# VectorE's order in a scan step: the product with C before or after the expert group's addition

### What does this kernel compute?

```python
dA = jnp.exp(dt[..., None] * A)                     # 1024 channels, 16 states
dBx = dt[..., None] * Bm[:, :, None, :] * xs[..., None]
def step(h, inp):
    dA_t, dBx_t, C_t = inp
    h = dA_t * h + dBx_t
    y_t = jnp.einsum('bdn,bn->bd', h, C_t)
    return (h, y_t)
...
def mix(proj):                                      # 16 experts
    pe = jnp.einsum('nc,ech->neh', x, proj)
    return jnp.einsum('ne,neh->nh', w, pe).reshape(B, T, H)
q, k, v = (mix(q_proj), mix(k_proj), mix(v_proj))
```

### What was edited?

In each step of VectorE's program the addition of the expert group is issued behind the product with C. In steps 24 to 27 one level of the routing (`choose(..., 4 * (s - 24) + 3)`) is issued between the scan's side and the product, as before, and no longer has the addition ahead of it.

```diff
@@ -1303,13 +1303,13 @@
                         scan(b, s)
                     if 24 <= s < 28 and real(b - 1):
                         choose(b - 1, 4 * (s - 24) + 2)
-                    m, g = group_at(b, s - 1) if s else (b - 2, STEPS - 1 - QS)
-                    if real(m):
-                        add(m, slot if s <= QS else 1 - slot, g)
                     if 24 <= s < 28 and real(b - 1):
                         choose(b - 1, 4 * (s - 24) + 3)
                     if real(b):
                         weigh(b, s)
+                    m, g = group_at(b, s - 1) if s else (b - 2, STEPS - 1 - QS)
+                    if real(m):
+                        add(m, slot if s <= QS else 1 - slot, g)
                     if 24 <= s < 27 and real(b - 1):
                         choose(b - 1, 4 * (s - 24) + 4)
                     if s == 9 and real(b - 1):
```

### Where does the old version spend its time?

How to read it: one execution, slowest core, us unless ns; L and a number is a source line. 1 busy time by engine, 2 the same in 40 slices (tenths; PEclk the granted TensorE clock), 3 DMA queues, 4 the chain that set the end, 5 groups by cost and what they waited for, 6 DMA issues and landing times. The chain is left out here.

```text
span 3670.9 us, 56362 instructions
## 1 busy us (share of the span) xinstructions
PE 3132.0 (85%) x17449; PEld 2732.9 (74%) x17449; DVE 2838.9 (77%) x3290; ACT 2368.7 (65%) x4689; POOL 1927.4 (53%) x1180
## 2 busy tenths in 40 slices
PE   2544666999998989999999999998989999869999
PEld 2533545888887878887888888888888787757777
DVE  8814998888888787978797878888897993257776
ACT  5616978677777777777777777777777770033332
POOL 0014667566657575756666566656674851023433
PEclk9766778999999989999999999999999999979999
DMA  1222851656565655666564656565655767721111
GB/s 42 65 78 93 274 184 64 215 178 235 191 225 192 220 189 207 218 215 209 187 231 178 233 180 234 182 227 192 233 199 183 249 242 270 261 91 63 47 63 53
DMA packets 234495, 650.48 MB, mean 177 GB/s; under 512 B 18784, under 2 KB 110176, under 8 KB 233568
## 3 DMA queue, kind: packets, MB, share of 16 engines
q1 hardware_dynamic: 234208, 646.98, 51.0%
HBM read 590.03 MB, written 56.89 MB: 176 GB/s over the span
## 5 line engine op out<-in xcount | busy, mean ns | idle before, releaser
L781 POOL TENSOR_TENSOR la_y<-la_y,la_z 128x1024 f32<-128x1024 f32 x512 | 1229.9, 2405 | 868.0 <-DVE la_z L1162 847.3
L1152 DVE TENSOR_TENSOR_SCAN la_ps_d<-la_da,la_ps_d 128x1024 f32<-128x1024 f32 x512 | 1171.4, 2288 | 237.0 <-PE la_ps_d L1355 196.8
L929 ACT ACTIVATE la_da<-la_dt,la_a 128x255 f32<-128x255 f32 x2048 | 867.6, 497 | 2.8 <-DVE la_ps_d L1152 2.2
L919 ACT ACTIVATE la_dts<-la_dtx_t,la_bc_tok 128x512 f32<-128x512 f32 x1024 | 680.9, 715 | 135.0 <-PE la_ps_d L1355 117.5
L1355 PE MATMUL la_ps_d<-la_ident,la_dts 128*128 128x128 f32 x4096 | 579.5, 288 | 156.7 <-DVE la_z L1162 127.5
L1355 PEld LDWEIGHTS la_ps_d<-la_ident,la_dts 128*128 128x128 f32 x4096 | 510.1, 150 | 268.8 <-issue 183.3
L1379 PE MATMUL la_ps_p<-la_u_t,la_ring 128*128 128x256 f32 x2048 | 548.1, 416 | 104.7 <-DVE la_t L1190 100.9
L1162 DVE TENSOR_TENSOR la_z<-la_ps_d,la_c_all 128x1024 f32<-128x1024 f32 x512 | 621.2, 1213 | 8.6 <-POOL la_y L781 2.1
L1379 PEld LDWEIGHTS la_ps_p<-la_u_t,la_ring 128*128 128x128 f32 x2048 | 417.6, 209 | 179.1 <-DVE la_t L1190 61.7
L1370 PE MATMUL la_ps_q<-la_e_hi,la_x_hi 128*128 128x384 f32 x2048 | 500.6, 367 | 37.0 <-DMA la_e_lo<-wlo_scratch 32.5
L1370 PE MATMUL la_ps_q<-la_e_lo,la_x_hi 128*128 128x384 f32 x2048 | 457.2, 345 | 0.0
(11 more groups left out here) (258 smaller groups left out, 3649.3 us busy)
## 6 DMA issues: line engine op xcount, KB each, us to landing
la_e_hi<-whi_scratch SPq DMA_DIRECT2D x256, 768.0 KB, 5.1
la_e_lo<-wlo_scratch SPq DMA_DIRECT2D x256, 768.0 KB, 6.7
la_ring<-in_w_in SPq DMA_DIRECT2D x128, 512.0 KB, 3.8
la_c_all<-c_scratch SPq DMA_DIRECT2D x128, 256.0 KB, 4.3
la_ring<-in_w_out SPq DMA_DIRECT2D x64, 512.0 KB, 4.0
la_qkv<-in_w_qkv SPq DMA_DIRECT2D x32, 384.0 KB, 4.6
whi_scratch<-la_e_hi SPq DMA_DIRECT2D x32, 384.0 KB, 2.4
wlo_scratch<-la_e_lo SPq DMA_DIRECT2D x32, 384.0 KB, 3.4
```

Source lines behind the costliest of these rows:

```text
L781: G.tensor_tensor(y[:, ch], y[:, ch], z[:, s % 2], ALU.add).then_inc(y_added, 1)
L919: A.activation(dts[:, t % 2, j], dtx_t[:, j, half * HP:(half + 1) * HP], ACT.Copy, scale=bc_tok[:, slot, j, n:n + 1]).then_inc(dts_ready, 1)
L929: A.activation(da[:, t % DA_SLOTS, i, 1:T], dt[:, slot, c, 1:T], ACT.Exp, scale=a_w[:, c, n:n + 1])\
L1152: V.tensor_tensor_scan(ps_d[:, s % 2], da[:, s % DA_SLOTS].rearrange("p i t -> p (i t)"), ps_d[:, s % 2], 0.0, ALU.mult, ALU.add).then_inc ...
```

### How fast was the old version?

| | |
|---|---|
| time, median of 3 runs | 3673.83 us (3672.33 to 3689.63) |
| the profiled execution: its time, its span | 3672.64 us, 3670.9 us |
| granted TensorE clock, mean | 0.923 |
| busy, share of the span | PE 85%, DVE 77%, PEld 74%, ACT 65%, POOL 53% |
| stretch 1400 to 2000 us: PE, DVE, ACT, POOL busy | 560.64, 497.60, 455.19, 377.61 us |
| the same stretch: granted clock | 0.96 |

### What was predicted before the run?

TensorE was taken to bound the layer stage, VectorE close behind. Shorter TensorE waits for the product were to save some 15 us, counted as 12 because part is not won: likeliest 3662 us, range 3644 to 3678.

### What happened to the run time?

Run time stayed within half a per cent, up by 0.31%.

The changed kernel took 3688.24 us (median of 16 runs, 3682.14 to 3699.22) against 3678.15 us before (median of 16): the ratio is 1.0031, 95% interval 1.0019 to 1.0043, so about 11 us slower. The profiled execution spans 3686.2 us, at a mean granted clock of 0.922 against 0.923.

The account below looks back on a forecast made before the run.

Parts of the forecast that it names:

- TensorE bounds the layer stage, with VectorE close behind: Layer stage, which takes most of the time: TensorE sets the pace and VectorE is close behind; no size given.
- The step that failed: VectorE's steps: the addition (594 ns) only moves behind the product, so the next scan was to start as before.
- z is ready 0.6 us earlier: Product with C in each step: with the addition no longer ahead of it, its result z comes 0.6 us earlier.
- The gain: TensorE's waits for the product, 25.2 us per 1000: 0.6 us off each, some 15 us over steady work, counted as 12.
- no new wait of TensorE for the addition: Addition ends 0.6 us after the product; TensorE needs its bank only after 1.04 us of transposes, so no wait.
- The danger named for a slower outcome: Late addition holds back expert products, 0.3 us in a quarter of 512 steps: 38 us, 3700 us; slower by over 0.5%: 0.08.
- the three chances: Whole kernel: faster by over 0.5% 0.34, within 0.5% 0.58, slower by over 0.5% 0.08.

### Why was the prediction wrong?

The main cause of the measured slowdown is that the change makes the product with C follow right behind the scan whose result it reads. VectorE then starts it 0.19 us later than it starts an independent operation in that place (2.38 us after the scan's start, against 2.19 us for the addition), and a step in which VectorE waits for nobody takes 4.05 instead of 3.83 us. The addition, put between them in the old order, had filled that time for nothing. In 393 steps the addition alone had stood between the two; 0.22 us in each are about 86 us of VectorE's time, which agrees with the profile (VectorE busy 45.6 us more, idle ahead of the product 42.7 us more). Of these, 11 us reach the end (ratio 1.0031, interval 1.0019 to 1.0043).

Point by point:

- That TensorE bounds the layer stage, with VectorE close behind, held only as a mean. An extra VectorE operation of 0.2 us in the old order cost 11 us (ratio 1.0030) when it stood in nearly all steps, and nothing that could be told from zero (ratio 1.0000, interval 0.9986 to 1.0013) when it stood only in 12 of a batch's 32 steps, around the waits of VectorE for TensorE. So some of the other steps are VectorE's.
- The step that failed: "The next scan starts as before, since VectorE's sum per step is the same." The sum was taken from the operations' own lengths. These are indeed nearly the same, but the start of a dependent operation is not: 0.22 us per step were missing in the sum. Four runs show that the dependence is the cause, not the later addition. With scan and product cut in two, so that no operation reads the one right ahead of it, a step took 3.94 us in the old order and 3.95 us in the new one, and the new order cost 1.8 us in the means with a standard error of 2.6 us; with whole operations it cost 11.5 us with a standard error of 2.0 us. With a small extra operation placed between scan and product in the changed kernel, the product still started 2.39 us after the scan, and the kernel took 3692.8 us beside 3691.4 us without it; behind the product in the old order the same operation had cost 11 us. The kernel before had shown the later start as well: in its 59 steps without anything between scan and product, the product starts 2.39 us after the scan.
- "z is ready 0.6 us earlier" was too much for the same reason: 0.6 us of addition went away ahead of it, 0.19 us of waiting came, and the overlap of neighbours makes the addition's share 0.51 us. It is 0.32 us.
- The gain, 0.6 us on each of TensorE's waits for the product and 12 us in all, came to little. From 1400 to 2400 us these waits fell from 25.2 to 23.2 us, and those for the convolution, which VectorE also runs, rose from 25.7 to 27.2 us: half a microsecond gained. A second trace of each kernel gives 25.2 to 22.4 and 25.6 to 27.5 us.
- That no new wait of TensorE for the addition should arise held but for one: an expert product waits 1.3 us for an addition once, in both traces of the changed kernel and in neither of the kernel before. The danger named for a slower outcome, the late addition holding back TensorE's products at a cost of 38 us, was not what happened; the slower outcome came by a way that was not named.
- Most of the added time is absorbed: over the whole trace VectorE's idle time ahead of the scan fell from 237.0 to 175.7 us, and ahead of the convolution from 112.1 to 90.1 us.
- Of the three chances, the one that came true was the largest, within 0.5% (0.58). But the range ended at 3678 us, where the kernel before itself lies by sixteen runs (3678.15 us): it was set 12 us of gain below a first median of 3673.8 us, of three runs, and left no room for a loss.

The Trainium skill (VectorE: DVE Perf Modes, section The DRAIN you can't avoid) reports that eight copies with a semaphore after each took as long as eight with one at the end, and concludes that the semaphore costs nothing extra there. The runs here time another case, a product that waits for the scan right ahead of it and reads its result: it starts 0.19 us later, by the two timelines, so for such a pair the measurement decides.

Left open: how the 11 us spread over the kernel. In batches 0 to 14 two traces of one kernel differ by up to 7 us; the last batch is longer by 1.6 us in both traces of the changed kernel. The stretch behind the last scan, up to the last addition, is longer by 4.5 to 7.4 us in both (192.6 and 192.7 us against 185.3 and 188.1 us), though no product follows a scan there and VectorE waits for TensorE. How the later start of the product leads to that, or whether something else adds a part of the 11 us there, is not shown. The variant with the dependence removed outright did not answer it either: its product then read two SBUF tiles, was held up by GpSimd, and the kernel took 3806.0 us.

### What carries over to other kernels?

Where two VectorE operations depend on each other, an independent one between them is partly free: here it hid 0.19 us per step, and moving it away to give a consumer its data earlier gave back more than was won. Add up a step from start to start, and ask of each neighbour whether it reads the one ahead of it. Before counting on an earlier result, look for the steps in which its engine runs back to back: a part of the extra time there reached the end (0.2 us in 449 steps cost 11 us), while the same time in 12 of 32 steps around its waits cost nothing that could be measured. A late start of this kind can be read before the change is made, from any step in which the two operations already stand next to each other.

### What did the runs show of the hardware?

- The product that depends on the scan and stands right behind it starts 2.39 us after the scan's start at the median (2.32 us at the least), an independent operation 2.19 to 2.20 us; a third operation of 0.26 us fits in between without moving the product.
- Independent VectorE neighbours overlap in the records: the addition starts at 1873.64 us while the scan that began at 1871.45 us lasts 2.28 us, so 0.09 us before its end.
- A product of 1024 columns with one input in PSUM took 1.20 to 1.23 us beside a busy GpSimd; with both inputs in SBUF it took 1.2 us at the median but up to 3.24 us, and 1.63 us on average (609.3 us for the 375 products from 800 to 2900 us).
